# Decoder layer: one-PSUM-input mixtures, norm shifts as VectorE reductions, low-rank stage by halves, new orders

## The edit

- **Mixtures.** ScalarE now writes the previous token's share, from columns 0 to 254 of each sequence, plus the bias; a copy from a small table in SBUF writes the first columns of both channel halves at once. VectorE adds the current token's share over all 512 columns.
- **Norms.** The scale is written in place of the variance in a three-column table (mean, scale, -1), and one VectorE reduction with a product over the three gives the shift. The factor that scales the first norm back is a product of two columns, by the same means.
- **Low-rank stage.** The 512 tokens are laid out as two halves of 256 columns on the two halves of the partitions; the matmuls of the two halves stand next to each other. A gelu reads its two halves from two banks.
- **Buffers.** The last residual is written over x3, and the fourth normalised tile shares its buffer with the second.
- **Orders and banks.** The four engines' orders, the assignment of PSUM banks and the waits on them are all new. The last product and the last residual move into a fifth step, so there is one pipeline step more; the loop covers steps 6 to 13 in place of 5 to 14.

VectorE's order has scan_pp and rise of both channel halves between the third norm's shift and the second norm's statistics. The diff, cut to its core:

```diff
-    REST_W = 16 * 15
-    LAST = NG + 4
-    LOOP = (5, NG - 1)
+    REST_W = 16 * 14
+    LAST = NG + 5
+    LOOP = (6, 14)
...
-        HIDDEN_BANKS = [2, 3, 0, 1]
-        V_BANK = 2
+        psum = stack.enter_context(nc.psum_tensor("psum", [P, 8, 512], F32))
+        bank = [psum[:, n, :] for n in range(8)]
+        TR1_BANK = [4, 7]
+        K_BANK = [1, 6]
+        V_BANK = [7, 4]
+        R_BANK = [3, 2]
+        O_BANK = [3, 0]
+        TR2_BANK = [7, 6]
+        REC_BANK = [3, 0]
+        KEY_BANK = [1, 6, 4, 3, 7, 0, 4, 6]
+        VAL_BANK = [1, 3]
+        TR4_BANK = [4, 0]
+        U1_BANK, DOWN_BANK = 0, 4
+        LOW_BANK = [0, 6, 1, 1]
+        HIGH_BANK = [1, 7, 0, 0]
+        Y_BANK = [7, 2]
...
-                act.activation(nmean[n][:, :], mv[n][:, :, 0], ACT.Copy, scale=-1.0).then_inc(nmean_done[n], 1)
...
-                act.activation(half[:, :], lnv[1][:, :], ACT.Copy, scale=-0.5).then_inc(half_done, 1)
...
-                for t in range(TT):
-                    ins = act.activation(back[par][:, t:t + 1], lnc[:, t:t + 1], ACT.Exp,
-                                         bias=half[:, t:t + 1], scale=0.5)
-                ins.then_inc(back_done, 1)
-
-            def shift_of(n, g):
-                act.wait_ge(nmean_done[n], upto(g, 1))
-                act.wait_ge(rstd_done[n], upto(g, 1))
-                for t in range(TT):
-                    ins = act.activation(shift[n][:, t:t + 1], nmean[n][:, t:t + 1], ACT.Identity,
-                                         scale=rstd[n][:, t:t + 1])
-                ins.then_inc(shift_ready[n], 1)
+                    act.wait_ge(back_done, upto(g - 2, 1))
+                act.activation(ratio[par][:, :, 0], lnc[:, :], ACT.Exp, scale=0.5)
+                act.activation(ratio[par][:, :, 1], lnv[1][:, :], ACT.Exp, scale=-0.5).then_inc(ratio_done, 1)
...
-            def now_part(dst, f, src, name, norm):
-                m = MIXES.index(name)
-                w = now_w[:, m, f:f + 1]
-                out, x = seqs(dst, f), src[:, :].rearrange("p (s t) -> p s t", s=SEQ)
-                act.activation(out[:, :, 0:1], x[:, :, 0:1], ACT.Identity,
-                               bias=first_b[:, m, f:f + 1], scale=w)
-                return act.activation(out[:, :, 1:T], x[:, :, 1:T], ACT.Identity,
-                                      bias=col(norm + "_b", f), scale=w)
...
+            def share_before(dst, f, src, m):
+                if f == 0:
+                    act.activation(dst[:, :, :].rearrange("p c (s t) -> p c s t", s=SEQ)[:, :, :, 0],
+                                   lone[:, CH * m:CH * m + CH, :], ACT.Copy)
+                norm = MIXES[m][1]
+                return act.activation(seqs(dst, f)[:, :, 1:T], by_seq(src)[:, :, 0:T - 1], ACT.Identity,
+                                      bias=col(norm + "_b", f), scale=before_w[:, CH * m + f:CH * m + f + 1])
...
-                act.activation(pT[:, :], bank[3][:, :], ACT.Copy).then_inc(pT_done, 1)
+                    act.wait_ge(v1_mm, upto(g - 1, 4))
+                act.activation(pT[:, :], bank[U1_BANK][:, 0:W // 2], ACT.Copy).then_inc(pT_done, 1)
...
+            def both_halves(j):
+                lo, hi = LOW_BANK[j // 2], HIGH_BANK[j // 2]
+                at = (W // 2) * (j % 2)
+                first = psum[:, lo:lo + 1, at:at + W // 2].to_broadcast([P, 2, W // 2])
+                ap = [list(v) for v in first.ap]
+                ap[1][0] = 512 * (hi - lo)
+                return bass.AP(first.tensor, first.offset, ap)
 
             def gelu(g, j):
-                act.wait_ge(v1_mm, upto(g, 8, j + 1))
-                act.activation(hidden[:, j, :], bank[HIDDEN_BANKS[j % 4]][:, :], ACT.Gelu_apprx_tanh,
+                act.wait_ge(v1_mm, upto(g, 4, j // 2 + 1))
+                act.activation(seqs(hidden, j), both_halves(j), ACT.Gelu_apprx_tanh,
                                bias=vec[:, B1_AT + j:B1_AT + j + 1]).then_inc(gelu_done, 1)
...
             def project_u1(g):
                 pe.wait_ge(n4T_done, upto(g, 2))
                 for fi in range(CH):
-                    mm = pe.matmul(bank[3][:, :], w_u1[:, fi, :], n4T[:, fi, :],
-                                   start=(fi == 0), stop=(fi == CH - 1))
+                    for e in range(2):
+                        mm = pe.matmul(bank[U1_BANK][RANK * e:RANK * e + RANK, 0:W // 2], w_u1[:, fi, :],
+                                       n4T[:, fi, W // 2 * e:W // 2 * e + W // 2],
+                                       start=(fi == 0), stop=(fi == CH - 1))
                 mm.then_inc(u1_mm, 1)
 
             def project_v1(g, jj):
-                if jj == 0:
-                    pe.wait_ge(pT_done, upto(g, 1))
+                pe.wait_ge(pT_done, upto(g, 1))
                 for j in (2 * jj, 2 * jj + 1):
-                    r = RANK * (j % 2)
-                    pe.matmul(bank[HIDDEN_BANKS[j % 4]][:, :], w_v1[r:r + RANK, j // 2, :],
-                              pT[r:r + RANK, :], start=True, stop=True).then_inc(v1_mm, 1)
+                    at = (W // 2) * (j % 2)
+                    for e, to in ((0, LOW_BANK[jj]), (1, HIGH_BANK[jj])):
+                        rows = slice(RANK * e, RANK * e + RANK)
+                        mm = pe.matmul(bank[to][:, at:at + W // 2], w_v1[rows, j, :], pT[rows, :],
+                                       start=True, stop=True)
+                mm.then_inc(v1_mm, 1)
 
             def project_u2(g, jj):
                 pe.wait_ge(gelu_done, upto(g, 8, 2 * jj + 2))
                 for j in (2 * jj, 2 * jj + 1):
-                    r = RANK * (j % 2)
-                    pe.matmul(bank[4][r:r + RANK, :], w_u2[:, j, :], hidden[:, j, :],
-                              start=(j < 2), stop=(j >= FT - 2)).then_inc(down_mm, 1)
-
-            def open_with_b2(g):
-                for s in range(2):
-                    r = RANK * s
-                    pe.matmul(bank[s][:, :], ones[r:r + 1, :], b2_row[r:r + 1, :, :].rearrange("p e c -> p (e c)"),
+                    for e in range(2):
+                        mm = pe.matmul(bank[DOWN_BANK][RANK * e:RANK * e + RANK, 0:W // 2], w_u2[:, j, :],
+                                       hidden[:, j, W // 2 * e:W // 2 * e + W // 2],
+                                       start=(j == 0), stop=(j == FT - 1))
+                mm.then_inc(down_mm, 1)
+
+            def project_v2(g):
+                for e in range(2):
+                    r = RANK * e
+                    pe.matmul(bank[Y_BANK[e]], ones[r:r + 1, :], b2_row[r:r + 1, :, :].rearrange("p e c -> p (e c)"),
                               start=True, stop=False)
-
-            def project_v2(g, s):
                 pe.wait_ge(qT_done, upto(g, 1))
-                for t in (2 * s, 2 * s + 1):
-                    mm = pe.matmul(bank[s][:, C * (t % 2):C * (t % 2) + C], qT[:, P * t:P * t + P],
-                                   w_v2[:, :], start=False, stop=bool(t % 2))
+                for t in range(2):
+                    for e in range(2):
+                        rows = slice(RANK * e, RANK * e + RANK)
+                        mm = pe.matmul(bank[Y_BANK[e]][:, C * t:C * t + C], qT[rows, P * t:P * t + P],
+                                       w_v2[rows, :], start=False, stop=(t == 1))
                 mm.then_inc(v2_mm, 1)
...
+            def shift_of(n, g):
+                dve.wait_ge(rstd_done[n], upto(g, 1))
+                dve.tensor_reduce(shift[n][:, :], mv[n][:, :, :], AX.X, ALU.mult).then_inc(shift_ready[n], 1)
...
+            def scale_back(g, par):
+                dve.wait_ge(ratio_done, upto(g, 1))
+                if some(g - 1):
+                    dve.wait_ge(x1_done, upto(g - 2, 2))
+                dve.tensor_reduce(back[par][:, :], ratio[par][:, :, :], AX.X, ALU.mult).then_inc(back_done, 1)
...
-            def add_before(dst, f, src, name):
-                m = MIXES.index(name)
-                x = src[:, :].rearrange("p (s t) -> p s t", s=SEQ)
-                out = seqs(dst, f)[:, :, 1:T]
-                return dve.scalar_tensor_tensor(out=out, in0=x[:, :, 0:T - 1], scalar=prev_w[:, m, f:f + 1],
-                                                in1=out, op0=ALU.mult, op1=ALU.add)
...
+            def add_now(dst, f, src, m):
+                return dve.scalar_tensor_tensor(out=dst[:, f, :], in0=bank[src], scalar=now_w[:, CH * m + f:CH * m + f + 1],
+                                                in1=dst[:, f, :], op0=ALU.mult, op1=ALU.add)
...
+            def att_shares(g, f):
+                dve.wait_ge(ak_done, upto(g, 2, f + 1))
+                dve.wait_ge(av_done, upto(g, 2, f + 1))
+                dve.wait_ge(ar_done, upto(g, 2, f + 1))
...
-                dve.wait_ge(v2_mm, upto(g, 2, s + 1))
-                dve.tensor_tensor(pair(y_out, s), bank[s][:, :], pair(x3[par], s), ALU.add).then_inc(y_done, 1)
+                dve.tensor_tensor(pair(x3[par], s), bank[Y_BANK[s]], pair(x3[par], s), ALU.add).then_inc(y_done, 1)
```

(181 more changed lines are left out.)

1011 lines of the change are left out of this document (563 added, 448 removed).

## The program it belongs to

```python
h = layernorm_w(layernorm(x)); hh = time_shift(h)          # previous token, 0 for the first
xk, xv, xr = (h * m + hh * (1 - m) for m in (tmk, tmv, tmr))
k, v, sr = xk @ Wk.T, xv @ Wv.T, sigmoid(xr @ Wr.T)
a = layernorm(x) + (sr * wkv(decay, first, k, v)) @ Wo.T   # wkv: a running, max-shifted softmax over time
h = layernorm_w(a); hh = time_shift(h)                     # xk, xr from two more mixtures
x = x + a + sigmoid(xr @ Wrec.T) * (square(relu(xk @ Wkey.T)) @ Wval.T)   # 256 -> 1024 -> 256
x = x + attention_per_token(layernorm(x), ctx, ctx)        # 16 heads of 16: heads attend to heads, causal
x = x + gelu((layernorm(x) @ U1) @ V1 + b1) @ U2 @ V2 + b2 # ranks 256 -> 64 -> 1024 -> 64 -> 256
```

## The kernel as it stood

| | |
|---|---|
| time, median of 3 runs | 1202.7 us (1201.68 to 1202.82) |
| profiled execution, span | 1199.4 us |
| TensorE busy (matmuls) | 1020.8 us, 85% |
| VectorE busy | 952.5 us, 79% |
| ScalarE busy | 940.2 us, 78% |
| GpSimd busy | 901.1 us, 75% |
| chain that ended last, by engine | TensorE 46%, ScalarE 25%, VectorE 13%, issue 7%, GpSimd 6% |
| table loads of ScalarE | 70, 89.8 us |

### Profiler output for the unedited kernel

One profiled execution on the slowest core, in us unless ns is written; L12 is line 12 of the kernel. 1 busy time (PEld: TensorE's weight loads), 2 busy tenths in 40 slices (PEclk: granted clock), 3 DMA queues, 4 the chain that ended last, 5 costly groups with the idle time before them and its releaser, 6 DMA issues.

```text
span 1199.4 us, 14602 instructions
## 1 busy us (share of the span) xinstructions
PE 1020.8 (85%) x3584; PEld 586.0 (49%) x3584; DVE 952.5 (79%) x2092; ACT 940.2 (78%) x2007; POOL 901.1 (75%) x862
## 2 busy tenths in 40 slices
PE   2569698989899898989899898989898998969506
PEld 1237264654647363655646373645546473727202
DVE  3654889898989899798979898898979888757470
ACT  3778779888888979888888889888888888584504
POOL 0220997969696988969696978969696969978780
PEclk9889799999999999999999999999999999989767
DMA  5010020201111020201111110202011010201000
GB/s 176 18 23 31 1 53 1 71 0 54 18 54 19 9 62 1 72 0 53 18 53 18 33 38 1 72 0 62 9 53 36 17 37 0 54 1 36 1 17 18
DMA packets 38983, 38.54 MB, mean 32 GB/s; under 512 B 2932, under 2 KB 38648, under 8 KB 38904
## 3 DMA queue, kind: packets, MB, share of 16 engines
q1 hardware_dynamic: 30456, 29.38, 7.4%
q0 software_dynamic: 8448, 8.39, 4.6%
HBM read 29.38 MB, written 8.39 MB: 31 GB/s over the span
## 4 chain that ended last, share of the span: by engine, by line
PE 46%; ACT 25%; DVE 13%; issue 7%; POOL 6%; SPq 1%; DMA 0%; ACTq 0%; POOLq 0%; DVEq 0%
PE bank L832 18%; PE bank L889 12%; PE bank L920 5%; ACT n L480 4%; PE bank L839 4%; DVE bank L1345 4%; POOL prod L329 3%; ACT shift L473 3%; ACT q L480 3%; PE bank L913 3%; PE bank L932 2%; POOL prod L350 2%; DVE stat L1154 2%; ACT hidden L598 1%; ACT rr L546 1%
## 5 line engine op out<-in xcount | busy, mean ns | idle before, releaser
L329 POOL TENSOR_TENSOR prod<-q,kv_ctx 128x256 f32<-128x256 f32 (+5 forms) x448 | 360.1, 853 | 140.6 <-ACT q L480 140.6
L350 POOL TENSOR_TENSOR prod<-prob,v_dh 128x256 f32<-128x256 f32 (+3 forms) x256 | 383.9, 1606 | 0.0
L832 PE MATMUL bank<-xk,w_key 128*128 128x512 f32 x512 | 233.4, 605 | 11.3 <-DVE xk L1196 11.3
L889 PE MATMUL bank<-w_val,hidden 128*128 128x256 f32 x1024 | 225.9, 379 | 0.0
L1345 DVE TENSOR_REDUCE bank<-prod 128x64 f32<-128x256 f32 (+3 forms) x256 | 192.0, 819 | 34.8 <-POOL prod L350 25.4
L889 PEld LDWEIGHTS bank<-w_val,hidden 128*128 128x128 f32 x1024 | 193.5, 190 | 31.7 <-issue 6.7
L1318 DVE TENSOR_REDUCE score<-prod 128x16 f32<-128x256 f32 (+5 forms) x448 | 177.1, 466 | 19.5 <-POOL prod L329 19.4
L832 PEld LDWEIGHTS bank<-xk,w_key 128*128 128x128 f32 x512 | 97.7, 193 | 127.7 <-issue 111.0
L846 PE MATMUL bank<-ident,n 128*128 128x128 f32 x384 | 66.2, 302 | 103.4 <-ACT n L480 101.0
L565 ACT ACTIVATE hidden<-bank 128x512 f32<-128x512 f32 x128 | 74.1, 593 | 82.8 <-PE bank L832 82.7
L846 PEld LDWEIGHTS bank<-ident,n 128*128 128x128 f32 x384 | 49.3, 155 | 159.6 <-issue 153.7
(11 more groups left out here) (95 smaller groups left out, 1909.9 us busy)
## 6 DMA issues: line engine op xcount, KB each, us to landing
x_in<-in_x SPq DMA_DIRECT2D x16, 512.0 KB, 3.5
x<-in_x POOLq DMA_DIRECT2D x16, 512.0 KB, 5.7
kv_ctx<-in_ctx SPq DMA_DIRECT2D x16, 512.0 KB, 4.5
out<-y_out SPq DMA_DIRECT2D x16, 512.0 KB, 3.2
w_key<-in_wkey SPq DMA_DIRECT2D x1, 1024.0 KB
w_val<-in_wval SPq DMA_DIRECT2D x1, 1024.0 KB
w_k<-in_wk SPq DMA_DIRECT2D x1, 256.0 KB, 3.6
w_v<-in_wv SPq DMA_DIRECT2D x1, 256.0 KB, 4.4
```

Of the source, the lines that this page charges most:

```text
L329: ins = pool.tensor_tensor(o, a, b, ALU.mult)
L350: ins = pool.tensor_tensor(o, ph[:, HB * n:HB * n + HB, 0:keys].unsqueeze(2).to_broadcast(shape), vh[:, :, 0:keys].unsqueeze(1).to_broadca ...
L832: mm = pe.matmul(to[:, :], w[:, fi, P * f:P * f + P], src[:, fi, :], start=(fi == 0), stop=(fi == CH - 1))
L889: mm = pe.matmul(bank[6 + t // 2][:, C * (t % 2):C * (t % 2) + C], hidden[:, j, P * t:P * t + P], w_val[:, j, :], start=(j == 0), stop=(j ...
```

## Forecast, written ahead of the run

The prediction took TensorE, then VectorE at about 57.5 us, to bound each step. Steps 2 us shorter over some 14 full steps give 28 us, less a few for the extra stage: 1177 us, range 1143 to 1212.

## Measured

The kernel now needs 6.8% less time.

The changed kernel takes 1120.58 us (median of 4 runs, 1117.13 to 1123.83) against 1202.76 us before: a ratio of 0.9316, 95% interval 0.9289 to 0.9343.

A forecast was written before the change was run, and what follows sets the result against it.

The forecast's parts named there:

- TensorE is nearest to the limit: In a mid-run step read as 63.0 us, TensorE is busy 58.1 us, with under 5 us idle, mostly before the transposes.
- The halves save about 2 us of TensorE's time per step: Low-rank stage: n4T matmuls (3.9 us in two steps) and the last ones (4.3 us) each lose about half.
- ScalarE loses about 4 us per step net: ScalarE drops 16 shift operations (3.3 us) and about 12 tiny ones (3.4 us), but gains two table loads (2.6 us).
- A step of 63 us: A mid-run pipeline step before the change was taken as 63.0 us, the base for all engines' busy times.
- VectorE rises by 1.4 us and sets a floor of 57.5: Five small reductions add at most 5 x 0.28 us to VectorE's 56.1, making it the step's floor at about 57.5 us.
- The gain per step, 2 us: Steps of about 61 us, mostly through less idle time; 28 us over some 14 full steps.
- The extra stage takes back a few us at the end: The extra pipeline stage at the end takes back a few of the 28 us gained over the full steps.
- The other side: Shift's hop behind VectorE's scans, two table loads and gelu run make TensorE wait about 1 us more per step: 1217 us; slower 0.23.

## Looking back

### Why the prediction was wrong in size

The forecast was faster, and it was; but it gave 1177 us with a low end of 1143, and the kernel takes 1120.6 us.

**The main cause of the gain.** About half comes from the new orders and bank assignment, together with what came with them and was not undone (above all the mixtures' new form and the shift on VectorE): with about the matmuls and small operations of the kernel before put back into the changed kernel, it took 1164.7 us, 38.7 less than before. About a third comes from the lighter operations alone: with the low-rank halves and merged shift operations put into the kernel before, it took 1176.5 us, 26.9 less. The remaining 82.2 - 38.7 - 26.9 = 16.6 us appear only when both are there; the parts were rebuilt only roughly, so the shares are good to some us. The orders show in two waits. VectorE waited 26.2 us in nine steps for TensorE's last product, and 28.5 us with the lighter operations in the old orders; with the new orders this wait is gone in both kernels, the heavy and the light. TensorE waited 24.1 us in nine steps for normalised tiles, 16.6 us with the lighter operations in the old orders, and 1.8 us with about the old operations in the new ones (11.2 us in ten steps with the small operations alone put back). In full steps TensorE idles 2.3 us in place of 4.5, and VectorE 2.8 in place of 7.8.

**TensorE is nearest to the limit: right for the kernel before.** A step went from 66.9 to 61.9 us, about 5 less, of which TensorE's busy time gave 2.8 (62.4 to 59.6) and its idle time 2.2. In the changed kernel VectorE is as near, and of the chain that ended last TensorE holds 9% in place of 46%.

**The halves save about 2 us of TensorE's time per step: right.** The first product fell from 1.94 to 1.08 us per step (36 instructions of 486 ns of busy time to 80 of 135 ns, over nine and ten steps) and the last from 2.16 to 1.13, together 1.9 us. The Trainium skill ("TensorEngine Tiling (Array Packing)", section Key Properties) says that different tiles of the array can do their weight loads and matmuls in parallel; the trace agrees, as a 256-column matmul in a pair adds 135 ns of busy time where half of a full-array one of 512 columns is 243. The saving is not the same as the gain: with the halves alone in the kernel before, the time fell by only 8.3 us, because the wait ahead of the transposes grew from 24.1 to 31.7 us in nine steps.

**ScalarE loses about 4 us per step net: right.** It fell from 58.1 to 53.7 us, two more table loads included. What it is worth was left open in the forecast. Sixteen one-column operations put back ahead of the normalised tiles of the changed kernel cost 37.8 us, while 15 of them taken from the kernel before gained 11.1 us. In the old order that took 7.5 us off the wait for normalised tiles in nine steps, and TensorE then waited longer for a scan of VectorE (4.9 us to 9.1 us). That such a delay shows more in the new order because TensorE has little other idle time there is likely, but no run shows it by itself.

**A step of 63 us: wrong.** The stretch of 63 us that was read as one step was 0.94 of one; it held 211 matmul instructions where 3584 over 16 groups are 224. All busy times "per step" were 6% too small, and VectorE's load of 59.1 us per step was taken as 56.1. So the forecast's step of about 61 us lies near the measured 61.9 by luck: the step fell by 5 us from a start that was read 3.9 us too low.

**VectorE rises by 1.4 us and sets a floor of 57.5: wrong in both figures.** The small reductions take 0.15 us each, five to a step 0.75, where ScalarE's 0.28 was used; and VectorE's busy time stayed at 59.1 us per step. The changed kernel stands under 3 us above this load, but VectorE does not set the floor alone: at 61.9 us per step TensorE and VectorE are both busy 96% of the time.

**The gain per step, 2 us: the step that failed.** The forecast said that the gain must come mostly from idle time, and then allowed for a step that is shorter by little more than the removed TensorE work, 28 us in all: with TensorE at 56 us in a step of 61, its idle time stays at the 5 us read before. The better order got no figure of its own. In fact TensorE's idle time in a step was halved, and the step fell by 5 us. TensorE's wait of 24.1 us on normalised tiles in nine steps fell to 0.8 us in ten; new ones, 14.2 us on the copy of n4T (the fourth norm's transposed tile) and 5.2 us on the gelus, took some of it back. The new orders move the fourth norm's shift and normalising ahead of the scans' exponentials on ScalarE, put the value projections behind the first of the transposes, so that TensorE has other work between them, and move the last product and the last residual into a fifth step; that these moves do it is read from the orders and the waits and was not tried one by one.

**The extra stage takes back a few us at the end: not seen.** From the first to the thirteenth store of the output, twelve steps, the time fell from 801.8 to 745.4 us. The first store comes 20.8 us later, as it now stands in a later step, but from the thirteenth to the end it is 41.8 us less: together the ends gave 21 of the 77 us between the two profiled executions. What shortened them was not taken apart.

**A term that was not in the sum: the clock, and it is worth little.** Before, TensorE waited 2.67 or 2.68 us in one piece in each of nine steps; behind five of these waits the granted clock fell (in one of them to 0.90 and 0.81 over 6 us each, a mix of the two levels of 1.2 and 2.4 GHz), and behind four it did not. After, the emptiest slice of 6 us in the two steps looked at has 4.58 us of work, and the clock is 1.00 throughout. The Trainium skill ("TensorE: Matmul & The Clock Gate", section Part 1: The HAM clock gate) says that the clock is gated by how busy the engine has been of late; the trace agrees in so far as the clock fell, from 300 to 900 us, only behind these waits. For the projections of xr behind them this is 8 instructions of 572 ns of busy time per step before and of 496 ns after, 0.6 us of the 2.8. But little of it is time gained: where the clock stayed up, TensorE waited 1.2 us for VectorE's scan in the same place, and the stretch up to the first low-rank product took 5.94 us on average, against 6.11 us where it fell.

**The other side did not come.** The forecast feared that the shift's hop to VectorE and the run of eight gelus would cost TensorE 1 us per step. ScalarE does wait for the shifts, 7.6 us in nine steps, and TensorE for the gelus, 5.2 us in ten, but no single wait of TensorE is over 1.4 us.

**What stays open.** Sixteen small operations back gave a step of 65.1 us (its stores at 371.9 to 827.3 us in 7 steps); the same with 13 more and with the TensorE work gave 64.8 us. Why the heavier kernel's step is no longer was not settled. Nor was it tried which move in the orders gives the 38.7 us, nor what the mixtures' new form gives by itself.

### What to carry to other kernels

Measure the length of a pipeline step from an event that comes once per step before dividing anything by it. In this kernel, where several engines are over 85% busy, lighter operations were worth less in an order made for the heavy ones than in one made for them: about the same saving gave 27 us in the old orders and 44 us in the new. So when a change lays the orders anew, do not leave the idle time as it was: take the distance to the busiest engine's load as the room for gain, and put the low end of the range near it.

### What the runs showed of the hardware

Not expected: a reduction over three values with a product costs 149 ns on VectorE for four rows, half of one one-column operation of ScalarE (281 ns), of which it replaces four. And nine waits of TensorE of nearly one length, 2.67 or 2.68 us, did not all do the same to its clock: it fell behind five of them and stayed at 1.00 behind four. Up to the first low-rank product a fall cost only 0.2 us on average: the slower projections ran in a place where TensorE, with the clock up, waited 1.2 us for VectorE.
